# Ten extra bfloat16 products per group on TensorE in the second layer of a graph network

## The diff under test

Before each group's four products in layer 1, TensorE runs ten products of the constant `ones_b` (128 x 128) with the constant bias rows `b_msg` (128 x 512, bfloat16) into the whole bank that the group's own products then start afresh. The wait for VectorE to have added group g-4 moves ahead of them; the waits for the rows and the one-hots come behind them.

```diff
+WARM = 10
...
                 for k in range(8):
                     if live(i, k, 0):
                         g, slot = 8 * i + k, k % 4
+                        if later(g, 4):
+                            pe.wait_ge(S["sums1_added"], 2 * g - 6)
+                        for _ in range(WARM):
+                            pe.matmul(four(ps_sum[1][slot][:, :]), ones_b[:, :], bias_rows("b_msg"), start=True, stop=True)
                         pe.wait_ge(s_rows[1][k], 64 * i + 64)
                         pe.wait_ge(S["onehot1_ready"], g + 1)
-                        if later(g, 4):
-                            pe.wait_ge(S["sums1_added"], 2 * g - 6)
                         for j in (1, 0, 3, 2):
```

## The computation

```python
edge_index = jnp.stack([src, dst])
h = relu(layernorm(x))
# layer 0
m = relu(concat(h[src], edge_attr_64) @ W_msg.T + b_msg)
m = relu(m @ W_msg2.T + b_msg2)
h_neigh = segment_sum(m, dst) / max(count, 1)
x = x + concat(h, h_neigh) @ W_apply.T + b_apply
# layer 1
h = relu(layernorm(x))
ew = exp(edge_weight - segment_max(edge_weight, dst)[dst])
alpha = ew / segment_sum(ew, dst)[dst]
agg = normalize(segment_sum(alpha[:, None] * h[src], dst))
comb = normalize(0.5 * (h @ W_self + b_self + agg @ W_nb + b_nb))
x = x + layernorm(comb) * gamma + beta
```

## The kernel as it stood

| | value |
|---|---|
| time, median of three runs | 8341.85 us |
| profiled execution: time / span | 8333.68 us / 8331.9 us |
| busy over the span | PE 5614.9, DVE 3549.9, ACT 1167.0, POOL 6172.2 us |
| chain that ended last | POOL 67%, issue 22%, PE 5%, DMA 3%, DVE 2% |
| 5500 to 6500 us (layer 1): PE / DVE / POOL busy | 520.09 / 384.61 / 756.80 us, 799 gathers |
| its granted TensorE clock | 0.63 |
| 2000 to 4200 us (layer 0): granted TensorE clock | 0.91 |
| 8200 to 8332 us (the end): PE / DVE / POOL busy | 82.91 / 122.84 / 52.94 us |
| its granted TensorE clock | 0.70 |

### Its profile

The page is one execution under the profiler, slowest core; times in us unless marked ns, Lnnn a source line. Parts: engine busy times, 40 slices in busy tenths (PEclk is TensorE's granted clock), DMA queues, the critical chain, the costliest instruction groups (busy, mean ns, idle before and its releaser), DMA issues.

```text
span 8331.9 us, 88477 instructions
## 1 busy us (share of the span) xinstructions
PE 5614.9 (67%) x26549; PEld 4223.9 (51%) x26549; DVE 3549.9 (43%) x12565; ACT 1167.0 (14%) x2108; POOL 6172.2 (74%) x6486
## 2 busy tenths in 40 slices
PE   5888888888888888888845555555555555555556
PEld 4566556556566666555644444443344443434445
DVE  6444544533344433333553333333333333333337
ACT  3222222222222222222310000000000000000003
POOL 4777777777777777777767777777777777777775
PEclk8988988888998999898976776666656666666666
DMA  6333333333333333333322222222222222222223
GB/s 195 81 79 79 80 78 78 78 81 87 94 97 92 94 92 82 80 79 81 87 69 67 66 66 64 59 53 53 53 53 53 53 53 53 53 53 53 53 53 95
DMA packets 353136, 618.73 MB, mean 74 GB/s; under 512 B 125106, under 2 KB 227550, under 8 KB 338846
## 3 DMA queue, kind: packets, MB, share of 16 engines
q0 software_dynamic: 206336, 422.99, 20.1%
q1 hardware_dynamic: 133134, 183.58, 8.7%
q10 hardware_dynamic: 13200, 6.56, 0.3%
HBM read 576.76 MB, written 35.92 MB: 74 GB/s over the span
## 4 chain that ended last, share of the span: by engine, by line
POOL 67%; issue 22%; PE 5%; DMA 3%; DVE 2%; SPq 0%; ACT 0%; DVEq 0%; ACTq 0%; POOLq 0%
POOL rows_ring L499 67%; DMA rows_ring<-p_table,idx 2%; PE bank L1111 2%; PE bank L1179 2%; PE bank L1176 1%; PE bank L1108 0%; PE bank L1237 0%; DMA rows_ring<-h_table,idx 0%; DVE acc L1045 0%; SPq L318 0%; DVE acc L932 0%; DVE stat L1055 0%; DMA ht_rows<-rows_ring 0%; DVE work L1019 0%; DMA idx<-in_src_ring 0%
## 5 line engine op out<-in xcount | busy, mean ns | idle before, releaser
L499 POOL DMA_INDIRECT rows_ring<-p_table,idx x3224 | 3084.7, 957 | 1070.2 <-issue 967.3
L499 POOL DMA_INDIRECT rows_ring<-h_table,idx x3224 | 3071.5, 953 | 1000.2 <-issue 979.5
L932 DVE TENSOR_TENSOR acc<-acc,bank 128x128 f32 (+1 forms) x4836 | 1590.7, 329 | 4722.7 <-PE bank L1237 2434.1
L1237 PE MATMUL bank<-work,rows_ring 128*128 128x256 f32 x4832 | 1546.3, 491 | 1466.3 <-DMA rows_ring<-h_table,idx 1466.3
L1237 PEld LDWEIGHTS bank<-work,rows_ring 128*128 128x128 f32 x4832 | 1206.9, 290 | 1803.7 <-DMA rows_ring<-h_table,idx 1627.7
L935 DVE TENSOR_SCALAR onehot<-iota,dloc,coef 128x128 f32<-128x128 f32 x4032 | 1442.3, 372 | 11.4 <-ACT coef L564 9.2
L1111 PEld LDWEIGHTS bank<-wmat,work 128*128 128x128 f32 x6848 | 1049.8, 219 | 33.8
L1111 PE MATMUL bank<-wmat,work 128*128 128x128 f32 x6848 | 1042.8, 303 | 0.0
L1179 PE MATMUL bank<-work,we_sb 64*128 64x512 f32 x1612 | 993.5, 699 | 0.0
L1176 PE MATMUL bank<-ident,rows_ring 128*128 128x128 f32 x3224 | 544.4, 295 | 657.5 <-DMA rows_ring<-p_table,idx 655.9
L1111 PE MATMUL bank<-onehot,work 128*128 128x128 f32 x6448 | 932.0, 292 | 0.0
(11 more groups left out here) (127 smaller groups left out, 1055.8 us busy)
## 6 DMA issues: line engine op xcount, KB each, us to landing
work<-in_edge_t SPq DMA_DIRECT2D x202, 512.0 KB, 5.4
rows_ring<-p_table,idx POOLq DMA_INDIRECT x3224
rows_ring<-h_table,idx POOLq DMA_INDIRECT x3224, 2.5
ht_rows<-rows_ring SPq DMA_DIRECT2D x25, 256.0 KB, 2.5
p_table<-rows_ring SPq DMA_DIRECT2D x25, 256.0 KB, 2.6
work<-ht_rows SPq DMA_DIRECT2D x25, 256.0 KB, 2.9
h_table<-work ACTq DMA_DIRECT2D x25, 256.0 KB, 2.3
work<-h_table SPq DMA_DIRECT2D x25, 256.0 KB, 3.3
```

The source lines that it names most:

```text
L499: pool.indirect_dma_start(out=rows_ring[:, 16 * h + G * k + j, :], out_offset=None, in_=table[:, :], in_offset=bass.IndirectOffsetOnAxis(a ...
L932: dve.tensor_tensor(win, win, ps_sum[layer][k % slots][:, j * P:(j + span) * P], ALU.add).then_inc(added, 1)
L1237: ins = pe.matmul(ps_sum[1][slot][:, first:first + P * (1 + j % 2)], rows_ring[:, G * k + j, :], hot, start=j % 2 == 1, stop=j % 2 == 0)
```

## Expected

GpSimd's gathers, four per group in about 5.0 us, were taken to bound layer 1. No change for some 780 groups plus 6 us lost in the last 20 gave 8341.85 + 6 = 8348 us, range 8338 to 8366 us.

## Measured

Change in run time: +0.32%.

The changed kernel takes 8366.99 us (median of ten runs, 8362.67 to 8372.96) against 8339.75 us for the kernel before, run beside it (ten runs, 8334.65 to 8343.2): a ratio of 1.0032, with an interval of 1.0022 to 1.0042. It is slower by about 27 us, clear of the noise.

What follows compares the result with a forecast made beforehand.

Steps and rivals of the forecast that it cites:

- That term, put at nothing: Layer 1, some 780 groups before the closing ones: products sit mostly in TensorE's idle time, so no change in time.
- the price of the products at the high clock: Layer 1, each group's own products on TensorE: 1.6 us at the high clock, against 2.9 us at the low one.
- the estimate of 2.2 us: Layer 1, ten added products per group: each holds TensorE 0.22 us at a high clock, so ten cost 2.2 us.
- its loss there, 6 us: Last 20 groups of layer 1: 16 us if fully paid, partly hidden by slower VectorE, so a loss of 6 us.
- its worst case of 25 us: Last 20 groups: clock near 0.8, closing group over 6.5 us, TensorE sets the pace; some 25 us more, 8367 us.
- The prediction's 5.8 us: Last 20 groups: closing work of 1.47 + 0.95 + 1.16 us plus the ten products, about 5.8 us against 5.0 us.

## Afterwards

### Why the prediction was wrong

**The main cause.** The forecast was 8348 us, some 6 us above the kernel before, with a range that ended at 8366 us; the change costs 27 us (8366.99 against 8339.75 us). It does because it moves VectorE's one-hots, the weighted matrices that it writes for TensorE, onto the starts of GpSimd's gathers, which set the pace of layer 1. With the clock at 1.00 instead of 0.64, TensorE hands every group over at a nearly constant time, and VectorE starts on it a median of 0.525 us after a gather's start, instead of 0.594 us. Its 256-wide one-hot, 0.41 us long, then begins a median of 0.14 us ahead of the next gather and lies across its start. In the middle of the layer (4700 to 8150 us), where it begins 0.15 to 0.25 us ahead, all 250 such gathers are lengthened, by about 100 ns; where it begins 0.10 to 0.15 us ahead, 88 of 202 are; where it begins within 0.1 us ahead, none of 188 is. Gathers over 1000 ns rise from 173 to 399, and the layer's gathers take 3097.4 instead of 3071.5 us. That is 25.9 of the 29.5 us between the two profiled executions.

That it is the one-hots was shown by leaving them out: with all ten products in place, but without the one-hots, 17 gathers were over 1000 ns and the kernel was 0.46% faster than the kernel before on its chip (8320.45 against 8359.4 us); some 6 of these 39 us lie behind the last gather, where VectorE has less to do. That it is their place in time was shown by moving the products: the same ten products took 8361.68 us with all of them ahead of the waits, 8315.13 us with four behind and 8359.87 us with six behind, against 8340.36 us before on that chip. That it is not the instructions was shown by ten products of one column: a ratio of 1.0001 to the kernel before (0.9991 to 1.001).

The Trainium skill, in SBUF — State Buffer, section "Who interferes with whom", says that VectorE and GpSimd share a port pair of the on-chip memory, that `tensor_scalar` can take it in a two-port mode, and that the one who issues first holds it for its whole instruction while the other is blocked; the same page says that a DMA issued by GpSimd needs that path for its descriptors. The traces agree as to who blocks whom: the one-hots are `tensor_scalar` from memory to memory and lengthen the gathers, the additions read a PSUM bank and lengthen none. The port itself is seen in no row. That the holder blocks the other for its whole instruction is not borne out, and the measurement decides: the 188 one-hots that began within 0.1 us ahead of a gather issued first too, and lengthened none. Nor does a gather hold VectorE off for its whole 0.94 us: in the changed kernel, 256-wide one-hots that began 0.65 us or more after a gather's start took 0.40 to 0.45 us, and only the dozen that began 0.45 to 0.6 us after it took 0.48 to 0.60 us. In which part of its 0.94 us a gather needs the path stays open.

**The failed step.** The prediction took a gather for a constant 0.94 us plus 0.30 us of issue, so that products in TensorE's idle time would change nothing for some 780 groups. That term, put at nothing, measured 25.3 us: from layer 1's first gather to the first one of group 786 it took 3953.2 us before and 3978.5 us after. The 0.94 us is the undisturbed gather. The page before gave a mean of 953 ns, and the timeline before has a gather of 1.08 us behind the very group whose 1.58 us served as the price of the products at the high clock (the one at 6008.28 us):

```profile
6010.00 0.42 DVE L932 TENSOR_TENSOR acc<-acc,bank 128x256 f32 x1 [1.70 <-PE bank L1237]
6010.34 0.66 DVE L935 TENSOR_SCALAR work<-iota,dloc,coef 128x128 f32<-128x128 f32 x2
6010.74 1.08 POOL L499 DMA_INDIRECT rows_ring<-h_table,idx  x1 [0.30 <-issue]
```

The chain of waits names GpSimd alone there and shows no wait for VectorE, since the delay lies inside the gather's own duration and no semaphore tells of it.

**What held.** The clock rose, from 0.63 to 1.00 between 5500 and 6500 us, and TensorE kept up: in the whole layer GpSimd waited for it once, 0.3 us. Ten products take 2.16 us from the first start to the next product's (2.32 us as the row counts them), as the estimate of 2.2 us had it. A faster TensorE bought nothing by itself.

**The end of the layer.** The prediction put its loss there, 6 us, and its worst case of 25 us too. TensorE has hardly any idle time there (95 of the 100 us from 8200 to 8300 us are busy): the timeline of the changed kernel has one group with its closing work in 5.37 us (8264.49 to 8269.86). The prediction's 5.8 us added up row lengths, which overlap.

```profile
8264.49 2.32 PE L1234 MATMUL bank<-bias,ones_b 128*128 128x512 bf16 x10
8266.65 1.47 PE L1240 MATMUL bank<-work,rows_ring 128*128 128x256 f32 x8
8267.95 0.95 PE L1252 MATMUL bank<-onec,work 128*128 128x1 f32 x8
8268.86 1.16 PE L1112 MATMUL bank<-wmat,acc 128*128 128x128 f32 x8
8269.86 2.32 PE L1234 MATMUL bank<-bias,ones_b 128*128 128x512 bf16 x10
```

From the first product of group 786 to the end of the execution it took 156.4 us before and 158.0 us after: 1.6 us in place of the 6. The last 20 groups' products are spread over 3.8 us more (104.4 against 100.6 us from the first group's to the last one's), and what follows the last one is 2.2 us shorter. The worst case had nearly the right time for the wrong reason: its 8367 us was to come from a clock near 0.8 in the last 20 groups, and the clock was 1.00 from 8200 to 8300 us, where they lie. Its sum doesn't come out either: a closing group of 6.5 instead of 5.0 us, 20 times, is 30 us and not 25.

### What to carry to other kernels

When one engine sets the pace of a loop and another works beside it, a change that only moves the other one in time can change the pace, with no wait in the profile: compare the mean with the median duration of the pacing instruction, and see whether its long ones keep step with the loop. If they do, tabulate the excess against the phase of the other engine; here a shift of VectorE's median start from 0.594 to 0.525 us cost 27 us, and moving four of the products behind the waits was worth some 47 us with the same work. Before adding work to raise a clock, ask which engine the sooner result will start, and on what it will then fall.

### What was not expected of the hardware

A one-hot of 0.41 us on VectorE lengthens a gather's issue on GpSimd by about 0.1 us if it begins 0.15 to 0.25 us ahead of it (250 of 250), and not at all if it begins within 0.1 us ahead (0 of 188): the collision is a matter of a stretch of about 0.15 us in a period of 1.25 us. TensorE's weight load hides under a small product: a product of 256 columns put ahead of the real ones delayed their start by 0.12 us and their end by almost nothing (1.57 us became 1.47 us).
